# A recommendation tower on one core: the 16 leftover rows of layer 1 as one stacked rounded matmul

**Trace summary.** One profiled execution on the slowest core, in us unless ns is written; L12 is line 12 of the kernel. 1 busy time (PEld: TensorE's weight loads), 2 busy tenths in 40 slices (PEclk: granted clock), 3 DMA queues, 4 the chain that ended last, 5 costly groups with the idle time before them and its releaser, 6 DMA issues.

```text
span 951.8 us, 18128 instructions
## 1 busy us (share of the span) xinstructions
PE 908.1 (95%) x3610; PEld 667.8 (70%) x3610; DVE 727.3 (76%) x2358; ACT 640.2 (67%) x2191; POOL 725.2 (76%) x421
## 2 busy tenths in 40 slices
PE   0499999999999999999999999999999999999998
PEld 0167777777777777777777777777777777777774
DVE  4067887778888877888888778888877788888883
ACT  2047777776776777777777777776776777767663
POOL 6668888877888888888988888887866766666661
PEclk9799999999999999999999999999999999999999
DMA  5022211112222111122221111222111111111000
GB/s 192 12 62 55 57 47 41 41 40 53 55 54 55 44 39 40 44 55 54 55 54 41 39 41 47 55 54 55 52 33 39 36 50 52 52 52 47 7 1 0
DMA packets 33574, 45.29 MB, mean 48 GB/s; under 512 B 11057, under 2 KB 13873, under 8 KB 33426
## 3 DMA queue, kind: packets, MB, share of 16 engines
q1 hardware_dynamic: 29458, 42.97, 16.5%
q0 software_dynamic: 4096, 2.11, 1.6%
HBM read 6.43 MB, written 0.00 MB: 7 GB/s over the span
## 4 chain that ended last, share of the span: by engine, by line
PE 92%; POOL 3%; DVE 2%; issue 1%; DMA 0%; ACT 0%; DVEq 0%; POOLq 0%
PE bank L737 25%; PE bank L739 25%; PE bank L738 25%; PE acc L724 14%; POOL rows L315 3%; PE x_bank L686 1%; DVE acc_v L576 1%; PE bank L801 1%; DVE sums L641 0%; PE bank L701 0%; PE bank L780 0%; PE bank L796 0%; DMA rows<-in_tbl,ids_sb 0%; PE bank L807 0%; DMA ids_sb<-in_ids 0%
## 5 line engine op out<-in xcount | busy, mean ns | idle before, releaser
L343 POOL TENSOR_TENSOR acc_p<-acc_p,terms 128x1024 f32<-128x1024 f32 x223 | 535.1, 2399 | 167.8 <-ACT terms L460 165.2
L576 DVE SCALAR_TENSOR_TENSOR acc_v<-bank,scale,acc_v 128x128 f32<-128x128 f32 x1984 | 535.6, 342 | 164.0 <-PE bank L739 163.3
L460 ACT ACTIVATE terms<-bank,scale 128x128 f32<-128x128 f32 x1792 | 488.0, 383 | 226.6 <-PE bank L739 226.5
L737 PE MATMUL bank<-w_hi,cur_hi 128*128 128x512 f32 x1024 | 470.7, 460 | 3.6 <-DVE acc_v L576 2.2
L739 PE MATMUL bank<-w_hi,cur_lo 128*128 128x512 f32 x1024 | 406.3, 397 | 0.0
L738 PE MATMUL bank<-w_lo,cur_hi 128*128 128x512 f32 x1024 | 405.2, 396 | 0.0
L737 PEld LDWEIGHTS bank<-w_hi,cur_hi 128*128 128x128 f32 x1024 | 193.2, 189 | 87.6 <-issue 29.9
L738 PEld LDWEIGHTS bank<-w_lo,cur_hi 128*128 128x128 f32 x1024 | 194.0, 189 | 76.9 <-issue 37.1
L739 PEld LDWEIGHTS bank<-w_hi,cur_lo 128*128 128x128 f32 x1024 | 193.3, 189 | 46.8
L724 PE MATMUL acc<-z,w 128*128 128x512 f32 x320 | 163.0, 592 | 0.6 <-DVE z L530 0.6
L530 DVE TENSOR_TENSOR z<-rolled,x_bank 128x512 f32<-128x512 f32 (+1 forms) x155 | 104.8, 676 | 1.9 <-issue 0.6
(11 more groups left out here) (69 smaller groups left out, 234.3 us busy)
## 6 DMA issues: line engine op xcount, KB each, us to landing
rolled<-x_rep SPq DMA_DIRECT2D x496, 64.0 KB, 2.0
rolled<-x_rep SPq DMA_DIRECT2D x31, 192.0 KB
w<-in_w SPq DMA_DIRECT2D x1, 2048.0 KB, 8.7
rows<-in_tbl,ids_sb POOLq DMA_INDIRECT x64, 2.4
w_top_sb<-in_w_top SPq DMA_DIRECT2D x2, 512.0 KB, 9.2
next_rows<-in_tbl,next_ids POOLq DMA_INDIRECT x64, 2.4
w<-in_w_forth SPq DMA_DIRECT2D x1, 320.0 KB, 3.5
w_back<-in_w_back SPq DMA_DIRECT2D x1, 320.0 KB, 4.1
```

The costliest lines, as they stand in the source:

```text
L343: nc.gpsimd.tensor_tensor(acc4_p[:, par], acc4_p[:, par], terms[:, place], ALU.add).then_inc(s_added_p, 1)
L460: last = nc.scalar.activation(dest[:, c, hh], bank[:, N2 * hh:N2 * (hh + 1)], ACT.Copy, scale=scale[:, par, h, d:d + 1])
L576: nc.vector.scalar_tensor_tensor(out=total, in0=src, scalar=x_h, in1=total, op0=ALU.mult, op1=ALU.add).then_inc(s_added_v, 1)
L737: nc.tensor.matmul(bank[:], hi, w2_hi[:, g], start=True, stop=False)
```

**Starting point.**

| what | value |
|---|---|
| median of 3 runs (lowest to highest) | 954.53 us (953.76 to 954.77) |
| the profiled execution: its own time, its span | 953.59 us, 951.8 us |
| TensorE busy | 908.1 us, 95% |
| VectorE, ScalarE, GpSimd busy | 727.3 us (76%), 640.2 us (67%), 725.2 us (76%) |
| share of TensorE in the chain that ended last | 92% |
| busy from 400 to 500 us: TensorE, VectorE, ScalarE, GpSimd | 100.00, 81.42, 71.37, 84.17 us |
| waits of TensorE for VectorE's layer-1 products, 60 to 920 us | 0.6 us (one) |
| warming matmuls (line 709): records, busy, idle of TensorE before them | 16, 10.1 us, 23.2 us |
| first staging copy on ScalarE (line 418), in the chain | 45.80 us, takes 1.08 us |
| granted clock, share of full speed: 33 to 41, 41 to 47, 47 to 60 us | 0.69, 0.50, 0.90 |
| layer-1 product on VectorE, 128 x 512 or 96 x 512 (line 530), mean | 0.676 us |
| landing of one 64 KB shift of `x_rep`, median | 2.0 us |

**Computes.**

```python
x0 = stack([tbl_f[ids[:, f]] for f in range(32)], axis=1)      # (512, 32, 32): b, h, d
prev, outs = x0, []
for W in (filter_0, filter_1):                                 # (1024, 128), (4096, 128)
    z = einsum('bhd,bmd->bhmd', x0, prev).reshape(b, h * m, d)
    prev = relu(einsum('bpd,pn->bnd', z, W[0]))
    outs.append(prev)
z = concatenate(outs, axis=1).sum(-1)                          # (512, 256)
h = maximum(concatenate([z, dense_ctx], axis=1) @ W_top1 + b_top1, 0)
h = maximum(h @ W_top2 + b_top2, 0)
y = h @ W_top3
```

**Patch.** The product of group 4 is still formed over 96 rows (three copies of the 32 rows from k = 16), but is then turned into a stack of float32r parts: the high part in the first and third 32 rows, the remainder in the second 32; the weights are stacked as high, high, remainder. One rounded matmul over the 96 rows replaces the full float32 matmul of group 4. This adds per tile one ScalarE copy of 96 x 512 (`few_hi`) and one VectorE subtraction of 32 x 512 (`few_lo`). The product of group 4 moves to step 14, ahead of those of the other groups, its shift moves to the front of its tile's shifts, and its matmul stays the last of layer 1. It has semaphores of its own. Apart from this, the warming matmuls wait until the first 24 gathers have landed, where before they waited until GpSimd's queue had passed the issue of 27.

```diff
--- before.py
+++ after.py
@@ -55,11 +55,12 @@
 PER_STEP = HG * ED
 UNITS = G * PER_STEP
 J = 5
+FEW = 3 * F
 EARLY = 11
 LATE_TILES = 5
 GATHER_TILES = 8
 WARM = 8
-NEARLY = 5
+NEARLY = 8
 K1T = 3
 
 
@@ -67,7 +68,9 @@
 STAGE = 5
 X_T = 10
 X_REP = 11
-PRODUCT = [16, 18, 20, 22, 24]
+PRODUCT = [16, 18, 20, 22, 14]
+FEW_HI = 15
+FEW_LO = 18
 LAYER1 = [18, 20, 22, 24, 26]
 CUR1_HI = 27
 CUR1_LO = 28
@@ -196,6 +203,9 @@
         s_rolled = [sem(f"s_rolled{j}") for j in range(J)]
         s_scale = sem("s_scale")
         s_z1 = sem("s_z1")
+        s_z_few = sem("s_z_few")
+        s_few_hi = sem("s_few_hi")
+        s_few = sem("s_few")
         s_l1 = sem("s_l1")
         s_cur1_hi = sem("s_cur1_hi")
         s_cur1_lo = sem("s_cur1_lo")
@@ -284,18 +294,17 @@
 
                 again = not isinstance(tile, int)
                 sp.wait_ge(s_x_rep, tile + 1)
+                if again:
+                    sp.wait_ge(s_z_few, tile)
+                sp.dma_start(rolled[0:FEW, J - 1], x_rep[F // 2:F // 2 + FEW]).then_inc(
+                    s_rolled[J - 1], 16)
                 for j in range(J - 1):
                     if again:
-                        sp.wait_ge(s_z1, J * (tile - 1) + j + 1)
+                        sp.wait_ge(s_z1, (J - 1) * (tile - 1) + j + 1)
                     for q in range(Q):
                         k = Q * j + q
                         sp.dma_start(rolled[F * q:F * (q + 1), j], x_rep[k:k + F]).then_inc(
                             s_rolled[j], 16)
-
-                if again:
-                    sp.wait_ge(s_z1, J * tile)
-                sp.dma_start(rolled[0:3 * F, J - 1], x_rep[F // 2:F // 2 + 3 * F]).then_inc(
-                    s_rolled[J - 1], 16)
 
             shift(1)
             with sp.Fori(2, NT) as tile:
@@ -309,13 +318,13 @@
 
         @block.gpsimd
         def _(pool):
-            def gather(dest, of_ids, fields):
+            def gather(dest, of_ids, fields, landed=s_gather):
 
                 for f in fields:
                     nc.gpsimd.indirect_dma_start(
                         out=dest[:, f, :], out_offset=None, in_=tables[f],
                         in_offset=bass.IndirectOffsetOnAxis(ap=of_ids[:, f:f + 1], axis=0),
-                    ).then_inc(s_gather, 16)
+                    ).then_inc(landed, 16)
 
             def spots(fields, n):
 
@@ -330,7 +339,7 @@
                 pool.wait_ge(s_rows, t)
 
             def move_rows(t):
-                pool.wait_ge(s_gather, 16 * F * (t + 1))
+                pool.wait_ge(s_gather, 16 * (NEARLY + F * t))
                 nc.gpsimd.tensor_copy(rows[:, bass.ds(t, 1)].rearrange("p o f d -> p (o f) d"),
                                       next_rows[:]).then_inc(s_rows, 1)
 
@@ -370,10 +379,10 @@
 
             pool.wait_ge(s_ids, 16)
 
-            gather(rows[:, 0], ids[:, 0], range(F - NEARLY))
-            pool.sem_inc(s_nearly, 1)
+            gather(rows[:, 0], ids[:, 0], range(F - NEARLY), s_nearly)
             gather(rows[:, 0], ids[:, 0], range(F - NEARLY, F))
-            pool.wait_ge(s_gather, 16 * F)
+            pool.wait_ge(s_nearly, 16 * (F - NEARLY))
+            pool.wait_ge(s_gather, 16 * NEARLY)
             pool.sem_inc(s_rows, 1)
             gather(rows[:, 1], ids[:, 1], range(EARLY))
             tile_work(-1, 0)
@@ -381,7 +390,7 @@
             late = spots(range(EARLY, F), LATE_TILES * G)
             for k in range(PER_BLOCK - 2):
                 tile_work(k // 2, k % 2, late[k * G:(k + 1) * G], 1)
-            pool.wait_ge(s_gather, 16 * F * 2)
+            pool.wait_ge(s_gather, 16 * (NEARLY + F))
             pool.sem_inc(s_rows, 1)
 
 
@@ -405,6 +414,8 @@
             for g in range(0, G, 2):
                 nc.scalar.activation(w2_hi[:, g:g + 2], w2[:, g:g + 2], ACT.Copy).then_inc(
                     s_w2_hi, 1)
+            act.wait_ge(s_w1, 1)
+            nc.scalar.activation(w_few[:], w1[0:FEW, J - 1], ACT.Copy).then_inc(s_w_few_hi, 1)
             act.wait_ge(s_dense_in, DENSE_IN)
             nc.scalar.activation(dense_f[:], dense[:], ACT.Copy).then_inc(s_dense_hi, 1)
             nc.scalar.activation(w_dense_f[:], w_dense[:], ACT.Copy).then_inc(s_dense_hi, 1)
@@ -429,9 +440,17 @@
 
                 act.wait_ge(s_x_t, tile + 1)
                 if due(tile - 1):
-                    act.wait_ge(s_z1, J * tile)
+                    act.wait_ge(s_z_few, tile)
+                    act.wait_ge(s_z1, (J - 1) * tile)
                 dest, x_t = (x_rep, x_bank) if due(tile) else (x_first, first_x_bank)
                 nc.scalar.activation(dest[:], x_t[:], ACT.Copy).then_inc(s_x_rep, 1)
+
+            def few_hi(tile):
+
+                act.wait_ge(s_z_few, tile + 1)
+                if due(tile):
+                    act.wait_ge(s_l1, J * tile)
+                nc.scalar.activation(few[:], z1[0:FEW, J - 1], ACT.Copy).then_inc(s_few_hi, 1)
 
             def relu_hi(tile, par):
                 act.wait_ge(s_l1, J * (tile + 1))
@@ -470,6 +489,8 @@
                             copy_scale(tile, its_pair, par)
                         for tile, _, par in layer1_work(pair, p, s, X_REP):
                             copy_x(tile, par)
+                        for tile, _, _ in layer1_work(pair, p, s, FEW_HI):
+                            few_hi(tile)
                         for tile, _, par in layer1_work(pair, p, s, CUR1_HI):
                             relu_hi(tile, par)
                         if live(2 * pair + p) and s % WAYS == 1:
@@ -498,7 +519,6 @@
         def _(dve):
             for part in (sum1, sum2_v, sum2_p):
                 nc.vector.memset(part[:], 0.0).then_inc(s_zeroed, 1)
-            nc.vector.memset(z1[3 * F:, J - 1], 0.0).then_inc(s_zeroed, 1)
             dve.wait_ge(s_w1_in, 32)
             nc.vector.tensor_tensor(w1[:], w1[:], w1_back[:], ALU.add).then_inc(s_w1, 1)
             for n, g in enumerate(range(0, G, 2)):
@@ -514,20 +534,36 @@
             nc.vector.tensor_tensor(w_dense_f[2 * F:], w_dense[2 * F:],
                                     w_dense_f[2 * F:].bitcast(F32), ALU.subtract).then_inc(
                                         s_dense_f, 1)
-            dve.wait_ge(s_zeroed, 4)
+            dve.wait_ge(s_w_few_hi, 1)
+            nc.vector.tensor_tensor(w_few[2 * F:], w1[2 * F:FEW, J - 1],
+                                    w_few[2 * F:].bitcast(F32), ALU.subtract).then_inc(
+                                        s_w_few, 1)
+            dve.wait_ge(s_zeroed, 3)
 
             def product1(tile, j):
 
-                rows = slice(0, P if j < J - 1 else 3 * F)
+                few_rows = j == J - 1
+                rows = slice(0, FEW if few_rows else P)
                 if due(tile):
                     shifted, x = rolled[rows, j], x_bank[rows]
-                    dve.wait_ge(s_rolled[j], 16 * (Q if j < J - 1 else 1) * tile)
-                    dve.wait_ge(s_l1, J * (tile - 1) + j + 1)
+                    dve.wait_ge(s_rolled[j], 16 * (1 if few_rows else Q) * tile)
+                    if few_rows:
+                        dve.wait_ge(s_few, tile)
+                    else:
+                        dve.wait_ge(s_l1, J * (tile - 1) + j + 1)
                 else:
                     shifted, x = banks_rolled[j][rows], x_first[rows]
                     dve.wait_ge(s_x_rep, 1)
                     dve.wait_ge(s_first[j], 1)
-                nc.vector.tensor_tensor(z1[rows, j], shifted, x, ALU.mult).then_inc(s_z1, 1)
+                nc.vector.tensor_tensor(z1[rows, j], shifted, x, ALU.mult).then_inc(
+                    s_z_few if few_rows else s_z1, 1)
+
+            def few_lo(tile):
+
+                dve.wait_ge(s_few_hi, tile + 1)
+                part = few[F:2 * F]
+                nc.vector.tensor_tensor(part, z1[F:2 * F, J - 1], part.bitcast(F32),
+                                        ALU.subtract).then_inc(s_few, 1)
 
             def move_first():
 
@@ -627,6 +663,8 @@
                         for j in range(J):
                             for u, _, _ in layer1_work(pair, p, s, PRODUCT[j]):
                                 product1(u, j)
+                        for u, _, _ in layer1_work(pair, p, s, FEW_LO):
+                            few_lo(u)
                         for u, _, par in layer1_work(pair, p, s, CUR1_LO):
                             relu_lo(u, par)
                         for u, its_pair, _ in layer1_work(pair, p, s, SUM1):
@@ -655,6 +693,7 @@
         def _(pe):
             pe.wait_ge(s_ident, 16)
             pe.wait_ge(s_w1, 1)
+            pe.wait_ge(s_w_few, 1)
             pe.wait_ge(s_w2_lo, G // 2)
 
             def bank_free(tile, p, s, use):
@@ -681,7 +720,8 @@
                 pe.wait_ge(s_staged, tile + 3)
                 if live(tile):
                     pe.wait_ge(s_x_rep, tile + 2)
-                    pe.wait_ge(s_z1, J * (tile + 2))
+                    pe.wait_ge(s_z_few, tile + 2)
+                    pe.wait_ge(s_z1, (J - 1) * (tile + 2))
```

(17 more changed lines are left out.)

**After the run.** New time over old: 0.9864, so faster.

The changed kernel takes 941.42 us (median of 4 runs, 940.53 to 942.57) beside 954.65 us before (4 runs): the ratio is 0.9864, with a 95% interval from 0.9847 to 0.9881. It is 13.2 us faster; 20.2 us had been forecast, and 941.42 lies above the range.

A forecast was written before the change was run, and what follows sets the result against it. TensorE was taken to bound the kernel from 60 us to the end. Savings of 19.8 + 1.4 us, less 1 us for waits, made 20.2 us, so 934.3 us was forecast, from 932 to 940.

The forecast's parts named there:

- The start: Warming until about 46.8 us, as staging ends; 24 transposes then take 2.7 us, not 4.18: 1.4 us gained, less any overrun.
- What TensorE saves: Layer 1, group 4: one rounded matmul replaces the full one, 0.62 us cheaper a tile, 19.8 us over 32 tiles.
- priced at 0.24 us: Group 4's rounded matmul over 96 stacked rows, likened to L782 in the first dense layer, which takes 0.24 us.
- At most 1 us for waits: Layer 1: waits on the added copy and subtraction and the earlier product's sooner shift were counted at most 1 us.
- priced by its size: The added VectorE subtraction in each tile was put at about 0.6 us.
- VectorE's share of free time: Added copy and subtraction take 2% of a 27 us tile, on engines with a fifth of their time free.

The follow-up runs named there:

- second series: The changed kernel run once more, unaltered, as the base of the runs beside it: 941.35 us, ratio 0.9861 to the kernel before.

**Why the prediction was right in direction and too optimistic in size.**

**The main cause of what was measured.** TensorE is the bottleneck, and one of its five layer-1 matmuls a tile became a single pass: 0.58 us less in each of 32 tiles, some 18.6 us, read from TensorE's timelines and not tested by a run of its own. The start gave up to 1.4 us. Against that stands a new wait. VectorE's new subtraction, which makes the remainder part of the stack, reads both inputs from SBUF and is held up by GpSimd's folds of its accumulator `acc_p`, from 0.68 to as much as 2.38 us; VectorE then frees banks late, and TensorE waits. With one input of that subtraction taken from PSUM instead, the kernel took 936.07 us, where the changed kernel beside it took 941.35: this wait alone costs 5.3 us.

**What TensorE saves.** It was forecast that the last layer-1 matmul falls from 0.86 to 0.24 us, 19.8 us in 32 tiles. Measured from the transposes in front of it to the second mix matmul behind it, without waits, it is 0.58 us a tile (1.52 us down to 0.94), 18.6 us. Four transposes of 0.11 us and one mix step of 0.235 us are in both; without them the full matmul adds 0.85 us and the rounded one 0.27. The mechanism was right, the term 1.2 us too high: the rounded matmul had been priced at 0.24 us from one in another surrounding, in the first dense layer.

**"At most 1 us for waits" on the added work.** This is the step that failed: the waits cost some 8 us, 5.3 through the subtraction's two SBUF inputs and some 2.7 beside. The subtraction was priced by its size, at about 0.6 us, and set against VectorE's share of free time. It took 0.68 us where GpSimd was not in its way and 1.20 us in the mean, since 16 of the 32 met the fold of 128 x 512 (1.31 us) and ended 0.55 us after it. The trace before could have warned of it. There nearly every VectorE instruction of the loop has an input in PSUM (the products `x_bank`, the accumulations a bank), and the accumulations last 329 to 354 ns, all 1,984 of them. Of what recurs in every tile only the sums over `acc_p` and `acc_v` read two inputs from SBUF, and only among these are there outliers, if few: 2 of the 32 over `acc_p` and 3 of the 32 over `acc_v` last over 0.6 us.

```profile
L259 DVE SCALAR_TENSOR_TENSOR sum_p<-acc_p,sum_p x32: 412/415/1246, 103.0 to 934.9; 128x256 f32 x28, 128x256 f32<-128x256 f32 x4
L576 DVE SCALAR_TENSOR_TENSOR acc_v<-bank,scale,acc_v x1984: 329/341/354, 59.5 to 931.3; 128x128 f32<-128x128 f32 x199
```

(Kernel before, minimum, median and maximum in ns.) A maximum of three times the median, on one form of operands alone, was the sign; a mean does not show it. The Trainium skill's page "SBUF — State Buffer", section "Who interferes with whom", states that a VectorE instruction with two SBUF inputs contends with a GpSimd instruction that reads SBUF, while one with at most one SBUF input does not. The runs agree on both: up to 2,394 ns with two inputs, 683 to 684 ns in all 31 tiles with one. The same page of the Trainium skill, section "Summary: rules for kernel authors", says that of the two the second to issue blocks until the first has finished. With the subtraction moved two steps later it starts 0.08 us ahead of GpSimd's addition, and it is the addition that stretches, from 2.40 to 2.86 us, which agrees as to who pays. That version computes everything and takes 936.62 us. The trace of the changed kernel has starts that do not agree; they are in the last section.

**The rest of the waits.** Without the subtraction the kernel still takes 935.90 us, and TensorE's loads wait 46 times for VectorE, where they did 15 times before. With the product and its ScalarE copy put back behind the other products as well it is 14 times, and the new late matmuls, all in step 1 of a tile, are gone; so their early place is the likely cause. Each delays TensorE by only 0.1 to 0.3 us. In the trace without the subtraction a tile takes 26.81 us in the mean; 27.30 - 0.58 = 26.72 us would be free of new waits, so this costs about 0.09 us a tile, 2.7 us (an estimate from these means). That by itself was more than the 1 us forecast. Putting the product late was no cure: with product and copy late and no subtraction the stacked matmul waits about 0.4 us a tile for them, and the kernel took 943.85 us, 8.0 us more than with both early.

**The start.** Forecast: 1.4 us, as the warming matmuls move up to the transposes and these find full speed. The warming matmuls ran from 36.09 to 44.74 us, where 36.7 to 46.8 had been forecast. The granted clock in the 6 us before the transposes was 0.50 of full before and 1.00 after, the first four transposes fell from 1.12 to 0.66 us, and with the old start put back alone the first mix matmul came 10.10 us after the first transposes, not 8.70. By that comparison the term was right: 1.40 us. Beside the trace of the kernel before it comes out smaller: there 10.32 us passed, 1.62 more than after, and 0.58 of these belong to the rounded matmul of the first tile, which leaves 1.04 us. The low clock lasted longer in the trace with the old start put back (0.85 of full from 47 to 60 us, 0.90 before). In the profiled run the gathers also ended 0.3 us later than before.

**The sum.** 18.6 + 1.4 - 5.3 - 2.7 = 12.0 us, beside 13.2 measured (interval 11.4 to 14.6, from the ratio). The forecast's sum, 20.2, with 1.2 less for TensorE and 8.0 in place of 1 for waits, is the same 12.0. The direction and, in the main, both gains stood; the price of the waits did not. What the remaining 1.2 us are the runs do not settle.

**What to carry to other kernels.**

Price an added VectorE instruction by where its inputs lie, not only by its size: with two SBUF inputs beside a busy GpSimd it lasted here until 0.55 us after GpSimd's instruction, and 76% busy said nothing about a stall of 1.7 us in front of a bank release. Give it one PSUM input where the data allow it, or try another place for it, as the two steps here, which gave back 4.7 us with everything computed. Read from the trace of the new kernel which engine pays: here the subtraction won when it started 0.08 us ahead of an addition, and lost when it started 0.5 us ahead of a fold. A matmul fed by a chain over several engines may also need that chain started early, even where this costs the others some small waits.

**What the runs showed of the hardware.**

By the records a VectorE subtraction can lose to a fold that starts after it. In the changed kernel it starts at 601.68 us, while GpSimd issues a gather, and the fold starts at 602.19, before the 0.68 us are over; still it ends at 604.06, 0.56 us after the fold's end. In other tiles the fold starts just behind its end, and it isn't touched; and in the tile at 141.03 us the fold starts 0.14 us behind the subtraction's start, right after an addition and not after a gather, and there the subtraction keeps its 0.68 us and the fold takes 1.70 us in place of 1.30. First VectorE, then GpSimd, each with these three tiles:

```profile
601.68 2.38 DVE L565 TENSOR_TENSOR few<-z,few 32x512 fp32r<-32x512 f32 x1
...
357.01 0.68 DVE L565 TENSOR_TENSOR few<-z,few 32x512 fp32r<-32x512 f32 x1
...
141.03 0.68 DVE L565 TENSOR_TENSOR few<-z,few 32x512 fp32r<-32x512 f32 x1
```

```profile
602.19 1.31 POOL L358 TENSOR_TENSOR acc_p<-acc_p 128x512 f32<-128x512 f32 x1
...
357.69 1.30 POOL L358 TENSOR_TENSOR acc_p<-acc_p 128x512 f32<-128x512 f32 x1
...
141.16 1.70 POOL L358 TENSOR_TENSOR acc_p<-acc_p 128x512 f32<-128x512 f32 x1
```

What decides between the two was not tested. The Trainium skill's page "SBUF — State Buffer", in the section "Who interferes with whom", has the issue order decide who blocks; by the recorded starts the subtraction at 601.68 us came first and was blocked all the same, so either records do not show the issue order or the rule does not hold there.

In the last tile TensorE waits 2.2 us for VectorE behind a long reduction, in every trace. In some executions the clock then falls, in others it does not. Rows of the stretch with that wait and of the one behind it: the window, its us, busy times with counts in brackets of PE, PEld, DVE, ACT and POOL, the granted clock as a share of full speed, then DMA's share and GB/s. First the changed kernel, 900 to 910 us:

```profile
900.00:905.00 5.00, 2.78 (x8) 2.10 (x8) 4.65 (x17) 1.49 (x6) 2.35 (x1) 0.78 0.00 0
905.00:910.00 5.00, 5.00 (x19) 3.77 (x19) 2.17 (x9) 3.32 (x12) 2.40 (x1) 0.88 0.00 0
```

the same kernel, in the trace of its second series:

```profile
900.00:905.00 5.00, 2.91 (x13) 2.38 (x14) 4.36 (x17) 1.90 (x9) 2.35 (x1) 1.00 0.00 0
905.00:910.00 5.00, 5.00 (x22) 3.85 (x21) 4.00 (x16) 3.58 (x15) 4.18 (x2) 1.00 0.00 0
```

From the last transposes into `x_bank`, at 856.10 and 855.81 us, to the last mix matmul, the first took 63.30 us and the second 61.75 us. So 1.5 us hang on whether the clock falls after a pause of 2.2 us, which fits the two groups of times of this kernel (940.5 to 940.9 and 941.8 to 942.6 us). The trace with the old start shows 63.30 us there as well, so the 2.4 us between its median and that of the changed kernel may hold such a pause's price too. The trace of the kernel before has the fall as well (0.83 of full speed from 910 to 920 us), while half of the changed kernel's eight executions lie in its lower group of times; so a part of the measured 13.2 us may be this and not the change. The runs do not settle it.
